# Decoder layer: maximum split and cross normalisation on GpSimd, first-pass mask as 32x64 tiles, new orders on all engines

**Trace summary.** How to read it: one execution, slowest core, us unless ns; L and a number is a source line. 1 busy time by engine, 2 the same in 40 slices (tenths; PEclk the granted TensorE clock), 3 DMA queues, 4 the chain that set the end, 5 groups by cost and what they waited for, 6 DMA issues and landing times.

```text
span 750.7 us, 42808 instructions
## 1 busy us (share of the span) xinstructions
PE 674.7 (90%) x17986; PEld 554.8 (74%) x17986; DVE 661.8 (88%) x1652; ACT 564.7 (75%) x1350; POOL 461.1 (61%) x794
## 2 busy tenths in 40 slices
PE   0469999999999999999999999999999999999773
PEld 0247788888888887778878888788888788887662
DVE  6357999999999999999999999999999999999742
ACT  1357888888888887888888888888888888888531
POOL 7333666667666666567666666666666676666432
PEclk9979999999999999999999999999999999999865
DMA  6233222222222222222222222222222222222100
GB/s 194 61 71 85 37 39 41 39 43 43 41 39 41 44 43 39 39 42 45 40 39 41 45 43 42 37 41 46 41 38 42 43 45 40 37 43 42 30 19 12
DMA packets 167760, 34.34 MB, mean 46 GB/s; under 512 B 142096, under 2 KB 167056, under 8 KB 167568
## 3 DMA queue, kind: packets, MB, share of 16 engines
q1 hardware_dynamic: 166560, 29.80, 20.0%
q10 hardware_dynamic: 1008, 1.80, 0.7%
HBM read 10.58 MB, written 4.19 MB: 20 GB/s over the span
## 4 chain that ended last, share of the span: by engine, by line
DVE 62%; PE 18%; issue 10%; DVEq 3%; POOL 0%; ACT 0%; POOLq 0%
PE psum L802 15%; DVE self_neg_max L728 10%; DVE cross_neg_max L728 10%; DVE self_inv_sum L739 7%; DVE cross_neg_max L734 5%; DVE cross_inv_sum L739 5%; DVE ffn_hidden L765 3%; DVE rot_a L708 3%; DVE rot_b L711 3%; DVEq L603 3%; DVE moments L610 2%; DVE self_neg_max L734 2%; DVE ffn_gated L757 2%; DVE cross_qk L721 2%; PE psum L856 2%
## 5 line engine op out<-in xcount | busy, mean ns | idle before, releaser
L382 POOL TENSOR_TENSOR rot<-rot_a,rot_b 128x256 f32<-128x256 f32 x64 | 46.6, 729 | 114.9 <-DVE rot_b L711 114.9
L429 POOL TENSOR_TENSOR ffn_hidden<-ffn_hidden 128x384 f16<-128x384 f32 x64 | 59.0, 922 | 73.0 <-ACT ffn_hidden L551 73.0
L535 ACT ACTIVATE cross_stacked<-psum 128x1024 f16<-128x1024 f16 x64 | 65.5, 1024 | 22.0 <-PE psum L856 22.0
L728 DVE TENSOR_REDUCE cross_neg_max<-psum 128x16 f32<-128x1024 f32 x64 | 78.4, 1224 | 1.2 <-PE psum L802 0.5
L728 DVE TENSOR_REDUCE self_neg_max<-psum 128x16 f32<-128x1024 f32 x64 | 78.2, 1222 | 0.6 <-PE psum L802 0.4
L527 ACT ACTIVATE cross_probs<-psum 128x1024 f32<-128x1024 f32 x64 | 65.6, 1025 | 10.4 <-PE psum L802 3.4
L535 ACT ACTIVATE self_stacked<-psum 128x1024 f16<-128x1024 f16 x64 | 65.5, 1024 | 7.3 <-PE psum L856 3.5
L739 DVE RECIPROCAL cross_inv_sum<-psum 128x128 f32<-128x128 f32 x64 | 60.5, 945 | 7.6 <-PE psum L802 7.6
L739 DVE RECIPROCAL self_inv_sum<-psum 128x128 f32<-128x128 f32 x64 | 60.5, 945 | 6.1 <-PE psum L802 6.1
L527 ACT ACTIVATE self_probs<-psum 128x1024 f32<-128x1024 f32 x64 | 65.2, 1018 | 0.7 <-PE psum L802 0.6
L372 POOL TENSOR_TENSOR rstd<-var_eps,minus_half 128x3 f32<-128x3 f32 x70 | 61.4, 877 | 5.5
(11 more groups left out here) (129 smaller groups left out, 2025.0 us busy)
## 6 DMA issues: line engine op xcount, KB each, us to landing
self_key_diag<-self_stacked SPq DMA_DIRECT2D x256, 32.0 KB, 2.4
cross_key_diag<-cross_stacked SPq DMA_DIRECT2D x256, 32.0 KB
context<-in_ctx SPq DMA_DIRECT2D x64, 64.0 KB
out_x<-x_all SPq DMA_DIRECT2D x64, 64.0 KB, 1.8
x_all<-in_x SPq DMA_DIRECT2D x3, 896.0 KB, 6.1
x_all<-in_x SPq DMA_DIRECT2D x1, 832.0 KB, 11.9
w_int<-in_w_int ACTq DMA_DIRECT2D x1, 576.0 KB, 7.8
pick<-in_c_pick ACTq DMA_DIRECT2D x1, 512.0 KB, 7.8
```

The lines of the kernel that those rows point to most:

```text
L382: pool.tensor_tensor(rot[:].rearrange("p a h d -> p (a h d)"), rot_a[:].rearrange("p a b -> p (a b)"), rot_b[:].rearrange("p a b -> p (a b ...
L429: pool.tensor_tensor(F.hidden16[:, 1], F.hidden[:], F.hidden16[:, 0], ALU.subtract).then_inc(F.hidden_low, 1)
L535: act.activation(s.stacked[:, p.u].rearrange("p a n -> p (a n)"), s.lin.bitcast(F16), ACT.Copy).then_inc(s.stacked_ready, 1)
L728: dve.tensor_reduce(s.neg_max[:], s.scores.rearrange("p b (h k) -> p (b h) k", k=SEQ), AX.X, ALU.max, negate=True).then_inc(s.max_ready, 1)
```

**Timings so far.**

| | before |
|---|---|
| time, median of 3 runs (lowest to highest) | 749.15 us (747.34 to 751.4) |
| the profiled execution: its own time, its span | 752.5 us, 750.7 us |
| TensorE: matmuls busy, weight loads busy | 674.7 us (90%), 554.8 us (74%) |
| VectorE busy | 661.8 us (88%) |
| ScalarE busy | 564.7 us (75%) |
| GpSimd busy | 461.1 us (61%) |
| chain that ended last, by engine | VectorE 62%, TensorE 18%, issue 10% |

**Computes.**

```python
x = x + self_attention(_layernorm(x))            # rotated q, k; decay bias; causal mask; softmax; Wo
x = x + cross_attention(_layernorm(x), ctx)      # biases on q, k, v, out; softmax
x = x + ffn(_layernorm(x))                       # silu(x Wg) * (x Wu), then Wd; int weights / 127

# self attention, cut
scores = einsum('bhqd,bhkd->bhqk', q_rot, k_rot) / sqrt(dh) + decay_bias
scores = where(causal, scores, -inf)
out = einsum('bhqk,bhkd->bhqd', softmax(scores), v) @ Wo.T
```

**Change tried.**

- `split_max` for both attentions, and `normalize_cross`, move from VectorE to GpSimd.
- On GpSimd, the copy to float16 in `split_input` becomes a `tensor_scalar` with two immediate scalars in place of a product with a tile of ones.
- The causal mask of the first pass is added by eight products on tiles of 32 rows x 64 columns, 256 columns long, in place of two on 64 rows x 128 columns, 512 long. The constants are laid out for it.
- The order in the step of every engine and many lags are new. In the order of the DMA queue cross keys come ahead of self keys.

```diff
-        "c_bfloat": packed(BF16, np.eye(128), np.tile(future, (2, 2)), np.tile(np.eye(SEQ), (2, 8))),
+        "c_bfloat": packed(BF16, np.eye(128), np.tile(future, (2, 1)),
+                          np.tile(future.reshape(2, SLOT, SEQ).transpose(1, 0, 2).reshape(SLOT, 2 * SEQ), (4, 1)), np.tile(np.eye(SLOT), (4, 8))),
...
@@ sync, step @@
                 load_context(at(2))
+                spread_keys(B, at(4))
                 spread_keys(A, at(1))
-                spread_keys(B, at(3))
                 store(at(8))
...
@@ gpsimd @@
+            def split_max(s, p):
+                pool.wait_ge(s.max_ready, index(p, 1))
+                halves = s.neg_max[:].bitcast(BF16).rearrange("p (h a) -> p h a", a=2)
+                pool.tensor_tensor(halves[:, :, 0], s.neg_max[:], halves[:, :, 1], ALU.subtract).then_inc(s.max_split, 1)
...
-                pool.tensor_tensor(split[n][:, 0], source, one[:].broadcast_to([128, D]), ALU.mult).then_inc(split_high[n], 1)
+                pool.tensor_scalar(split[n][:, 0], source, 1.0, 0.0, ALU.mult, ALU.add).then_inc(split_high[n], 1)
...
+            def normalize_cross(p):
+                if p.first >= 1:
+                    pool.wait_ge(B.inputs_turned, index(p))
+                t = later(p, LAG_CROSS)
+                pool.wait_ge(rstd_ready, index(t, 1))
+                pool.tensor_scalar(normed[1][:], x_of(p), moments[:, t.u, 1, 0:1], rstd[:, t.u, 1:2], ALU.subtract, ALU.mult).then_inc(normed_ready[1], 1)
...
             def step(at):
+                split_ffn(at(7))
+                split_max(B, at(5))
+                hidden_low(at(8))
+                cross_low(at(4))
                 add_rotation(at(1))
+                split_low(at(1))
                 inverse_deviation(at(0))
-                split_low(at(1))
+                split_max(A, at(2))
+                normalize_cross(at(3))
                 normalize_ffn(at(6))
-                split_ffn(at(6))
                 split_self(at(0))
-                hidden_low(at(7))
-                cross_low(at(3))
                 add_out_bias(at(3))
...
@@ scalar, step @@
-                cross_values(at(4))
-                take_shift(B, at(5))
-                take_stacked(B, at(4))
-                turn_ffn_in(at(7))
-                exponent(B, at(5))
-                self_high(at(1))
-                self_values(at(1))
-                take_shift(A, at(2))
-                ffn_tanh(at(7))
+                take_stacked(A, at(1))
                 turn_cross_in(at(3))
-                take_stacked(A, at(1))
                 exponent(A, at(2))
+                turn_self_in(at(0))
                 hidden_high(at(7))
-                turn_self_in(at(0))
+                take_shift(B, at(4))
                 cross_high(at(3))
+                cross_values(at(3))
+                exponent(B, at(4))
+                self_high(at(0))
+                turn_ffn_in(at(6))
+                self_values(at(0))
+                take_stacked(B, at(3))
+                ffn_tanh(at(6))
+                take_shift(A, at(1))
...
@@ vector @@
-            def normalize_cross(p):
...
-            def split_max(s, p):
...
             def step(at):
-                maximum(A, at(3))
-                split_max(A, at(3))
-                normalize_cross(at(4))
-                invert(B, at(6))
-                scale_mixed(B, at(6))
-                normalize_self(at(1))
-                ffn_gated(at(8))
-                add_residual(B, at(6))
-                ffn_hidden(at(8))
-                add_qk_bias(at(4))
-                maximum(B, at(5))
-                split_max(B, at(5))
-                invert(A, at(3))
+                add_residual(A, at(3))
                 ffn_residual(at(8))
-                scale_mixed(A, at(3))
-                rotate(at(1))
-                add_residual(A, at(3))
                 all_moments_after_first(at(0))
+                maximum(A, at(2))
+                invert(B, at(5))
+                scale_mixed(B, at(5))
+                normalize_self(at(0))
+                ffn_gated(at(7))
+                add_residual(B, at(5))
+                ffn_hidden(at(7))
+                maximum(B, at(4))
+                add_qk_bias(at(3))
+                invert(A, at(2))
+                scale_mixed(A, at(2))
+                rotate(at(0))
...
@@ tensor @@
             def self_mask(p):
-                for n in range(2):
-                    half = slice(SEQ * n, SEQ * (n + 1))
-                    last = mm(A.scores[:, n, :], future[half], key_is[half], False)
+                for half in range(2):
+                    for c in range(4):
+                        rows = slice(SLOT * c, SLOT * (c + 1))
+                        keys = A.scores[SEQ * (c % 2):SEQ * (c % 2 + 1), c // 2, :].rearrange("p (n k) -> p n k", k=SEQ)
+                        last = mm(keys[:, :, SLOT * half:SLOT * (half + 1)], future_half[rows, half], key_is[rows], False)
                 last.then_inc(A.scores_ready, 1)
...
             def step(at):
-                mix(A, at(3))
+                scoresT_first(B, at(5))
                 self_qkv(at(1))
-                scoresT_first(B, at(5))
+                scoresT_rest(B, at(5))
+                project(A, w_self_out, at(3))
                 down(at(8))
-                turn_max(B, at(5))
                 turn_slots(B, at(4))
+                scores(A, at(2))
                 turn_ffn(at(7))
-                project(A, w_self_out, at(3))
-                scoresT_rest(B, at(5))
-                scores(A, at(2))
                 self_mask(at(2))
+                sum_weights(B, at(5))
                 gate_up(at(7))
-                sum_weights(B, at(5))
                 mix(B, at(5))
+                turn_slots(A, at(1))
                 turn_max(A, at(2))
                 scoresT_first(A, at(2))
+                project(B, w_cross_out, at(5))
                 turn_cross(at(3))
-                turn_slots(A, at(1))
                 scoresT_rest(A, at(2))
-                project(B, w_cross_out, at(5))
+                scores(B, at(4))
                 cross_qkv(at(3))
-                scores(B, at(4))
                 turn_self(at(0))
                 sum_weights(A, at(2))
+                mix(A, at(2))
+                turn_max(B, at(4))
```

More of the change, by code:

```diff
@@ L101, in build @@
         ident16 = sb("ident16", [128, 128], F16)
-        c_bfloat = sb("c_bfloat", [128, 128 + TOK + 8 * SEQ], BF16)
-        identb, future, key_is = c_bfloat[:, 0:128], c_bfloat[:, 128:128 + TOK], c_bfloat[:, 128 + TOK:]
+        c_bfloat = sb("c_bfloat", [128, 128 + 3 * SEQ + 8 * SLOT], BF16)
+        identb, future = c_bfloat[:, 0:128], c_bfloat[:, 128:128 + SEQ]
+        future_half = c_bfloat[:, 128 + SEQ:128 + 3 * SEQ].rearrange("p (n q) -> p n q", n=2)
+        key_is = c_bfloat[:, 128 + 3 * SEQ:].rearrange("p (n k) -> p n k", k=SLOT)
         pick = sb("pick", [128, 2 * HPAIRS, TOK], BF16)
@@ L118, in build @@
         eps = sb("eps", [128, 1])
-        one = sb("one", [128, 1])
         gate_tanh = sb("gate_tanh", [128, 3, HEADS])
@@ L348, in _ @@
             pool.memset(eps[:], EPS)
-            pool.memset(one[:], 1.0)
             pool.memset(A.slots[:], 0.0).then_inc(self_slots_cleared, 1)
@@ L385, in split_low @@
             @for_live_pairs
+            def split_max(s, p):
+                pool.wait_ge(s.max_ready, index(p, 1))
+                halves = s.neg_max[:].bitcast(BF16).rearrange("p (h a) -> p h a", a=2)
+                pool.tensor_tensor(halves[:, :, 0], s.neg_max[:], halves[:, :, 1], ALU.subtract).then_inc(s.max_split, 1)
+            @for_live_pairs
             def split_low(p):
@@ L646, in _ @@
             dve.wait_ge(self_loaded, 64)
-            dve.tensor_copy(A.shift[SEQ:128, :], future[SEQ:128, 0:SEQ]).then_inc(shift_rest_ready, 1)
+            dve.tensor_copy(A.shift[SEQ:128, :], future[SEQ:128]).then_inc(shift_rest_ready, 1)
             done(dve.tensor_scalar(w_self16[:, 0], w_self, W_SCALE, None, ALU.mult))
@@ L728, in maximum @@
                 dve.tensor_reduce(s.neg_max[:], s.scores.rearrange("p b (h k) -> p (b h) k", k=SEQ), AX.X, ALU.max, negate=True).then_inc(s.max_ready, 1)
-            @for_live_pairs
-            def split_max(s, p):
-                dve.wait_ge(s.max_ready, index(p, 1))
-                halves = s.neg_max[:].bitcast(BF16).rearrange("p (h a) -> p h a", a=2)
-                dve.tensor_tensor(halves[:, :, 0], s.neg_max[:], halves[:, :, 1], ALU.subtract).then_inc(s.max_split, 1)
             @for_live_pairs
@@ L772, in step @@
             def step(at):
-                maximum(A, at(3))
-                split_max(A, at(3))
-                normalize_cross(at(4))
-                invert(B, at(6))
-                scale_mixed(B, at(6))
-                normalize_self(at(1))
-                ffn_gated(at(8))
-                add_residual(B, at(6))
-                ffn_hidden(at(8))
-                add_qk_bias(at(4))
-                maximum(B, at(5))
```

(10 more changed lines are left out.)

**Predicted.** TensorE was to bound the kernel: 10.53 - 0.30 - 0.1 - 0.1 = 10.0 us per pair, saving 0.5 x 64 = 32 us, so 749 - 32 = 717 us; 8 chances in 10 between 696 and 752 us.

**Outcome.** Slower: a run takes 0.63% more time than it did.

| | before | after |
|---|---|---|
| median of 20 runs each (lowest to highest) | 750.76 us (747.34 to 753.9) | 755.49 us (750.0 to 761.19) |
| ratio after / before, 95% interval | | 1.0063 [1.0044, 1.0081] |
| the profiled execution: its own time, its span | 752.5 us, 750.7 us | 752.33 us, 750.5 us |

The change makes the kernel slower by 0.6%, although VectorE lost what was to be taken from it. Busy time of the page after (busy, share of the span, instructions; PE is TensorE's matmuls, PEld its weight loads, DVE VectorE, ACT ScalarE, POOL GpSimd), then the stretch from 200 to 600 us of the same trace, in the columns of the earlier trace rows: the five busy times in that order, then TensorE's granted clock, the busy share of the DMA engines and the GB/s that they moved.

A forecast was written before the change was run, and what follows sets the result against it.

The forecast's parts named there:

- VectorE lets go: VectorE: two maximum splits (0.64 and 0.63 us) and the cross normalisation (0.39 us) leave it, 1.66 us less per pair.
- The forecast's 8.9 us: VectorE: time per pair it alone would allow after the change, 10.53 - 1.66 us.
- TensorE becomes the limit at 10.0 us per pair: TensorE: becomes the limit; the step falls from 10.53 to 10.0 us per pair, less 0.30, 0.1 and 0.1 us.
- the mask: TensorE's mask: on smaller tiles that can work side by side, 0.22 us in place of 0.32, 0.1 us less.
- The 0.30 us of idle time per pair: TensorE: its visible idle time, 11.4 us in 400, counted as saved in the new step.
- the 0.1 us of tails: TensorE: modelled tails may hide some 0.1 us more per pair, counted as saved too.
- The new orders must fit it: All engines' lists: condition that the new orders fit a step of 10.0 us per pair; given no size.
- The way to the slower side: Score banks' loop: a split waiting behind GpSimd operations adds 0.2 us per pair, 762 us; slower by over 0.5%: 0.17.
- GpSimd's costs: GpSimd: normalisation 0.84 us, splits perhaps 0.4 us each, copies a little more; from 6.9 to near 8.7 us per pair.

**Why the prediction was wrong.**

**The main cause.** The change gave TensorE the room that was forecast and took it back with a new wait: in the new orders the cross keys land after TensorE wants them, in 25 of 38 turns of the loop. In the kernel after, TensorE stood still for 29.3 us over the span for the DMA copies of the cross keys. With half of those copies left out and nothing else changed, the kernel took 723.45 us in place of 755.49; with ScalarE's copy of the cross slots moved ahead of its copies of self values, and nothing left out, 726.83 us. The kernel before took 749 us beside these runs.

**VectorE lets go: right.** The forecast took 1.66 us per pair from VectorE and said that it would stop being the limit. Its busy time from 200 to 600 us fell from 384 to 335 us of 400, and TensorE no longer waits for it there. Per pair that is 10.1 to 8.9 us, so 1.2 us came off and not 1.66: in the trace the lengths of neighbouring operations on VectorE overlap, so the sum of the lengths is more than the time that they hold the engine. The forecast's 8.9 us agrees by luck, since it took the 1.66 us from the whole step of 10.53 us.

**TensorE becomes the limit at 10.0 us per pair: right in kind, 0.1 us off.** With half of the DMA copies of the cross keys left out, TensorE was busy for 399.61 of 400 us at 10.13 us per pair. The term that was mis-sized is the mask: 0.1 us was to be saved by tiles that work side by side. From start to the next group's start it takes 0.32 us before (401.54 - 401.22) and 0.34 us after (404.12 - 403.78); eight products on small tiles are no shorter here than two on large ones. By the code the eight go to four tiles of the array, two to each, so each tile still passes 2 x 256 = 512 columns, as each of the two larger ones did; that this is the reason was not tested. The 0.30 us of idle time per pair could be won, as supposed; the 0.1 us of tails was not measured by itself.

**"The new orders must fit it": this is the step that failed.** The sum asked of each engine only that its work fit into a step. It did not ask whether data arrive in time, and it left out the one worker that is no engine, the DMA queue. The cross keys go from TensorE's transposes through ScalarE to four DMA copies, and back to TensorE within one turn of the loop. The distance can be read off the two new lists: ScalarE has the copy of the cross slots behind the feed-forward input and the self values, and TensorE begins its step with the cross keys. Measured from the end of ScalarE's copy to TensorE's use, the distance fell from 8.0 us to 4.6, while issues and landing took 5.0 us in a turn that waits. The lengths in the profile of before would have warned, but not by their medians: three issues of some 0.65 us until the fourth, and 2.4 us from there to its landing, make about 4.4 us (an estimate from its rows) and just fit into 4.6. In the kernel after single issues took up to 1.96 us and the time from an issue to its landing up to 3.6 us; a distance of 8.0 us hides that, and one of 4.6 us does not. The Trainium skill has a rule on this ("DMA: Bandwidth & Descriptors", section "Rules for kernel authors"): issue a DMA early, and wait for it late, so that its fixed cost overlaps with compute. The trace agrees: at 8.0 us nothing waited for the copies, at 4.6 us TensorE waited 25 times in 400 us, 18.0 us in total.

**The way to the slower side: named wrongly for this kernel, but real.** The forecast put it in the score banks' loop (each pair's scores pass through the same two banks), with a split that waits behind other work on GpSimd, and 762 us. That the kernel did come out slower, at 755.49 us, does not bear this out: from 200 to 600 us no product of the kernel after waits for a split. With the splits alone moved to GpSimd and all else as before, the self split behind the low parts of self keys in its list, TensorE did wait for the self split, 14.6 us in 400, and the kernel took 738.79 us; with the split one place earlier, 718.75 us. So one exchange of two lines on GpSimd was worth 20 us.

**GpSimd's costs: too high, without effect.** A split takes 0.22 us there, not 0.4; the cross normalisation 0.80 us, where 0.84 was supposed; the copy with immediate scalars 0.30 us, less than the 0.40 of the product with ones that it replaces. GpSimd's busy time came to 7.9 us per pair (296.13 us in 400), not 8.7:

```profile
L390 POOL TENSOR_TENSOR self_neg_max<-self_neg_max 128x16 bf16<-128x16 f32 x38 | 8.4, 220 | 0.0
...
L411 POOL TENSOR_SCALAR cross_normed<-x_all,moments,rstd 128x128 f32<-128x128 f32 x38 | 30.3, 797 | 0.3 <-issue 0.3
...
L401 POOL TENSOR_SCALAR ffn_split<-ffn_normed 128x128 f16<-128x128 f32 x38 | 11.3, 297 | 0.0
```

**What the parts are worth.** The two splits alone, in the orders of before and with the self split placed early, bring the kernel to 718.75 us. The other parts of the change were not needed for that. Whether the cross normalisation on GpSimd or the new mask would add to it was not tried alone; with the wait for the keys gone, the whole change is still some 5 to 8 us slower than the splits alone (723.45 us with half of the key copies, 726.83 us with ScalarE's copy moved, against 718.75). That 718.75 us lies so near the forecast's 717 is chance: the kernel that took it has neither the new mask nor the new orders, which the forecast's sum counted on.

**What to carry to other kernels.**

When the orders of in-order engines are laid out anew, follow each value that leaves TensorE and comes back, with every copy and DMA issue between, and compare its length with the distance that the two lists leave; that each engine's work fits into the step says nothing about it. A DMA counts there with its issues and its landing, even if its engines are only 23% busy, as here, and with the longest that the trace shows and not the median. An operation that moves to an idle engine should stand there where its input arrives, ahead of work that can wait.

**What the runs showed of the hardware.**

The four copies of 32 KB each, issued one after another, took 5.0 us from the end of ScalarE's copy to the last landing in a turn that waits, though the DMA engines were only 23% busy from 200 to 600 us. An issue took 0.61 us in the median and up to 1.96, and an issue with its landing 2.0 us in the median and up to 3.6.

On TensorE, groups of 32-column products cost about 0.1 us more each when a product on the whole array comes next in place of another such group: the sums and mixed values of cross attention take 0.46 us each in the old orders, where they follow each other, and 0.57 and 0.58 us in the new ones; the mixed values of self attention go the other way, 0.57 us in the old orders and 0.45 us in the new. The Trainium skill ("TensorEngine Tiling (Array Packing)", section "Key Properties") says that a change of the tiling mode, not just of the tile, drains the engine. The traces agree in direction, with 0.1 us per such change; no run isolates it.
